# VectorE normalises every row, the choices are turned in one step, the last batch's sums get buffers of their own, and the tail is reordered

### Which function is being tuned?

```python
def layernorm(x):                       # over 128 features, eps 1e-5
    return (x - mean(x)) / sqrt(var(x) + eps)

def attention(xn):                      # 16 heads, F = 16, value width 8
    q, k, v = (heads(xn @ W) for W in (Wq, Wk, Wv))
    q, k = feature_map(q), feature_map(k)   # [1, x/2, outer(x,x)/(4*sqrt(2))]
    qkv = tril(q @ k.T) @ v
    denom = sum(q * cumsum(k), -1)
    return heads_joined(qkv / (denom + 1e-9)) @ Wo

def ffn(xn):                            # 8 experts of 64, two chosen per token, one shared of 128
    scores = sigmoid(xn @ gate_w.T + lb_bias)
    topw, topi = top_k(scores, 2); topw = topw / (topw.sum(-1) + 1e-8)
    out = 0
    for e in range(8):
        m = topi == e
        wmean = (topw * m).sum() / max(m.sum(), 1)      # one number per expert, over all tokens
        out += where(m.any(-1), mlp_e(xn) * wmean, 0)
    return out + mlp_shared(xn)         # mlp: silu(x @ gate.T) * (x @ up.T) @ down.T

out = x + attention(layernorm(x)) + ffn(layernorm(x))   # x: [16, 512, 128] float32
```

### What was edited?

ScalarE's normalising (`last_chunk`) goes, with the operand `shift`; VectorE normalises all four chunks. The transposes of batches 12 to 15 and the last quarter of the routing come one or two sections earlier. The choices of all batches are turned, copied and stored once, in iteration 1's section 8; VectorE starts the second half's choice ahead of the low parts of batch 2, and makes the second half's weights behind two tiles of iteration 2. Batch 15 gets buffers, semaphores and a bank of its own for its denominators, sums, reciprocals and output; in the tail its scan, reciprocal and attended values come earlier, the result of batch 14 later, and its attention part is added ahead of the last tile's down products. The core of the diff:

```diff
+        last_num, last_rec, last_att = (raw[:, n, :] for n in range(3))
+        last_den, last_denr = raw[:, 3, 0:S // OCT], raw[:, 3, S // OCT:2 * S // OCT]
+
+        last_den_in, last_num_in, last_recip_out, last_rec_in = (sem(n) for n in (
+            "last_den_in", "last_num_in", "last_recip_out", "last_rec_in"))
...
         def out_bank(b):
-            return x1 if is_last(b) else B_OUT[:]
+            return (x1, s1)[b - LAST[0]] if is_last(b) else B_OUT[:]
...
-            def store_choices(part):
-
-                sp.wait_ge(selT_ready, part + 1)
-                quads = slice(part * QUADS // HALVES, (part + 1) * QUADS // HALVES)
-                sp.dma_start(sel_d.rearrange("(q b) e (c p) -> (b e c) q p", b=4, p=P)[:, quads],
-                             selT[:, quads]).then_inc(sel_out, 16)
-                sp.wait_ge(sel_out, 16 * part + 16)
+            def store_choices():
+
+                sp.wait_ge(selT_ready, 1)
+                sp.dma_start(sel_d.rearrange("(q b) e (c p) -> (b e c) q p", b=4, p=P), selT[:]).then_inc(sel_out, 16)
+                sp.wait_ge(sel_out, 16)
...
+                        sums_in(NB - 1)
                     reciprocal_round(f)
                     residual(f)
-                if two:
-                    store_choices(1)
...
                 if isinstance(i, int) and i == NB:
-                    sums_in(NB - 1)
                     reciprocal_round(NB - 1)
                 if experts:
                     result_out(f, PIECES)
...
             def reciprocal_round(f):
+                last = very_last(f)
+                denr_at, rec_at, through = (last_denr, last_rec, last_recip_d) if last else (denr[:], rec[:], recip_d)
                 sp.wait_ge(recip_ready, f + 1)
-                sp.dma_start(recip_d.rearrange("h (k s) -> (h k) s", s=S // OCT), denr[:]).then_inc(recip_out, 16)
-                sp.wait_ge(recip_out, f * 16 + 16)
-                if not isinstance(f, int) or f > 0:
+                sp.dma_start(through.rearrange("h (k s) -> (h k) s", s=S // OCT), denr_at).then_inc(
...
-            def last_chunk(b):
-
-                act.wait_ge(shift_ready, 1 if b < X_GROUPS[3][0] else 2)
-                act.wait_ge(xt_ready, b - 3)
-                row = b * NC + NC - 1
-                nc.scalar.activation(xn[b % 4][:, NC - 1, :], xnT[:, row * D:row * D + D], ACT.Identity,
-                                     bias=shift[:, row:row + 1], scale=rstd[:, row:row + 1]).then_inc(xn_act, 1)
...
             def beside_second(k):
 
                 if k == 0:
                     transposed(10)
                     transposed(11)
-                    last_chunk(13)
                 elif k == 1:
                     sums_out_of_psum(0, 3)
                     quad_out(2)
-                    last_chunk(14)
+                    transposed(12)
+                    transposed(13)
                 elif k == 2:
                     logits_out(2)
-                    last_chunk(15)
+                    transposed(14)
+                    transposed(15)
                 elif k == 3:
-                    transposed(12)
-                    transposed(13)
                     v_out(1)
+                    quad_out(3)
                 elif k == 4:
                     sums_out_of_psum(1, 0)
-                    transposed(14)
-                    transposed(15)
+                    logits_out(3)
                 elif k == 5:
                     qk_hi(2, 0)
                     qk_hi(2, 1)
-                    quad_out(3)
                 elif k == 6:
-                    logits_out(3)
                     sums_out_of_psum(1, 1)
                 elif k == 7:
                     qk_hi(2, 2)
                     qk_hi(2, 3)
                 elif k == 8:
-                    choices_out(0)
+                    choices_out()
                 elif k == 9:
                     sums_out_of_psum(1, 2)
 
...
                     dve.wait_ge(xt_ready, b - 3)
-                for c in range(NC if b < FIRST_BY_ACT else CHUNKS):
+                for c in range(NC):
                     normalise_chunk(b, c)
 
             def six_and_seven(n):
 
-                if n % CHUNKS == 0:
-                    dve.wait_ge(xt_ready, 3 + n // CHUNKS)
-                normalise_chunk(6 + n // CHUNKS, n % CHUNKS)
+                if n % NC == 0:
+                    dve.wait_ge(xt_ready, 3 + n // NC)
+                normalise_chunk(6 + n // NC, n % NC)
...
             def choices_of_all():
...
                 first()
                 second()
                 token_counts()
+                route_weights(0)
+                first, second = choice(1)
+                first()
                 qk_lo(2, 0)
                 qk_lo(2, 1)
-                route_weights(0)
+                second()
                 qk_lo(2, 2)
                 qk_lo(2, 3)
-                first, second = choice(1)
-                first()
-                second()
                 shared_down()
                 copy_xv(2)
                 dve.wait_ge(qk_ps, 3 * 4)
                 split_x(3, xb_hi, xb_lo, xb_hi_ready, xb_ready)
                 scan(0)
-                route_weights(1)
...
                 hidden(1)
+                if first:
+                    route_weights(1)
                 reciprocal(f)
                 hidden(2)
...
                 a, b = LAST
                 scan(a)
+                reciprocal(a)
                 product(a, 0)
                 product(a, 1)
                 parts(a, 0)
                 product(a, 2)
                 parts(a, 1)
-                reciprocal(a)
                 product(a, 3)
                 parts(a, 2)
+                scan(b)
                 product(a, 4)
                 parts(a, 3)
+                reciprocal(b)
                 parts(a, 4)
                 numerator(a)
                 attended(a)
-                reciprocal(b)
-                dve.wait_ge(att_ready, a + 1)
-                scan(b)
                 product(b, 0)
                 product(b, 1)
                 parts(b, 0)
                 product(b, 2)
                 parts(b, 1)
-                result(a)
+                numerator(b)
                 product(b, 3)
                 parts(b, 2)
+                attended(b)
                 product(b, 4)
                 parts(b, 3)
-                numerator(b)
+                result(a)
                 parts(b, 4)
-                attended(b)
...
@@ -1416,42 +1408,39 @@
                     elif k == 1:
                         weighted(0, 3)
                         routing_logits(2)
+                        transpose_batch(12)
+                        transpose_batch(13)
                     elif k == 2:
                         transpose_logits(2)
+                        transpose_batch(14)
+                        transpose_batch(15)
                     elif k == 3:
-                        transpose_batch(12)
-                        transpose_batch(13)
                         values()
+                        routing_logits(3)
                     elif k == 4:
                         weighted(i, 0)
-                        transpose_batch(14)
-                        transpose_batch(15)
+                        transpose_logits(3)
                     elif k == 5:
+                        pe.wait_ge(logits_ready, QUADS)
                         projection(0)
                         projection(1)
-                        routing_logits(3)
                     elif k == 6:
-                        transpose_logits(3)
                         weighted(i, 1)
                     elif k == 7:
                         projection(2)
                         projection(3)
                     elif k == 8:
-                        choices(0)
+                        choices()
                     elif k == 9:
...
+                def choices():
+
+                    pe.wait_ge(sel_ready, HALVES)
...
                     elif k == 2:
                         gates(1)
-                        if first:
-                            choices(1)
...
                 gate(b, 4)
                 pe.wait_ge(silu_ready, b * TILES + 2)
                 up(b, 4)
-                pe.wait_ge(y_turned, a + 1)
-                for j in range(TILES):
+                pe.wait_ge(hid_ready, b * TILES + 2)
+                for j in range(TILES - 1):
                     down(b, j)
-                attention_out(b)
+                pe.wait_ge(att_ready, b + 1)
+                nc.tensor.matmul(out_bank(b), wo_s[:], last_att, start=False, stop=False, skip_group_check=True)
+                pe.wait_ge(hid_lo_ready, b * TILES + TILES)
+                j = TILES - 1
+                for n, (w, h) in enumerate(((wd_hi, hi_of(b, j)), (wd_lo, hi_of(b, j)), (wd_hi, lo_of(b, j)))):
+                    last = nc.tensor.matmul(out_bank(b), w[:, j, :], h, start=False, stop=(n == 2), skip_group_check=True)
+                last.then_inc(out_ps, 1)
```

(87 more changed lines are left out.)

36 lines of the change are left out of this document (16 added, 20 removed).

### What did one profiled run look like?

One profiled execution on the slowest core, in us unless ns is written; L12 is line 12 of the kernel. 1 busy time (PEld: TensorE's weight loads), 2 busy tenths in 40 slices (PEclk: granted clock), 3 DMA queues, 4 the chain that ended last, 5 costly groups with the idle time before them and its releaser, 6 DMA issues.

```text
span 607.4 us, 14184 instructions
## 1 busy us (share of the span) xinstructions
PE 572.7 (94%) x4334; PEld 338.6 (56%) x4334; DVE 412.1 (68%) x758; ACT 456.4 (75%) x604; POOL 254.5 (42%) x483
## 2 busy tenths in 40 slices
PE   9868886999999999999999999999999999999994
PEld 4434444656565555666566655556565665555562
DVE  7984659767577585757676675857575766748285
ACT  6678996758878787878787787878787877878432
POOL 1323574234444453444444444434444344435331
PEclk9889998899999999999999999999999999999998
DMA  3962136236656463636456564636364565636323
GB/s 106 342 210 100 35 110 195 70 115 165 169 160 175 139 185 102 157 103 179 138 163 171 158 177 127 169 113 159 118 179 139 162 173 154 181 122 144 58 61 68
DMA packets 119606, 87.34 MB, mean 144 GB/s; under 512 B 77792, under 2 KB 88416, under 8 KB 119008
## 3 DMA queue, kind: packets, MB, share of 16 engines
q1 hardware_dynamic: 118528, 86.93, 50.8%
q10 hardware_dynamic: 1056, 0.13, 0.1%
HBM read 27.14 MB, written 9.57 MB: 60 GB/s over the span
## 4 chain that ended last, share of the span: by engine, by line
PE 76%; issue 7%; ACT 7%; DVE 6%; DMA 2%; SPq 1%; POOL 1%; ACTq 0%; DVEq 0%; POOLq 0%
PE ps_av L1264 23%; PE ps_s L1236 15%; PE ps_x L1216 9%; PE ps_x L1284 9%; PE ps_x L1218 6%; PE ps_x L1217 6%; PE ps_x L1289 3%; ACT wts L528 2%; PE ps_x L1303 2%; PE ps_av L1177 2%; ACT sil L547 1%; DMA xnT<-in_x 1%; ACT xnT L487 1%; POOL wts L473 1%; ACT raw_sums L535 1%
## 5 line engine op out<-in xcount | busy, mean ns | idle before, releaser
L528 ACT ACTIVATE wts<-ps_s 128x1024 f32<-128x1024 f32 x320 | 312.0, 1027 | 44.1 <-PE ps_s L1236 42.1
L425 POOL TENSOR_SCALAR_AFFINE_SELECT wts<-wts 128x256 f32<-128x256 f32 x256 | 126.5, 517 | 149.6 <-ACT wts L528 147.8
L1264 PE MATMUL ps_av<-wts,v_padded 128*10 128x512 f32 (+3 forms) x2048 | 152.1, 438 | 1.6 <-ACT raw_sums L535 0.8
L1236 PE MATMUL ps_s<-q_stack,k_stack 64*128 64x512 f32 (+3 forms) x1024 | 125.2, 350 | 10.5 <-ACT wts L528 8.3
L1236 PEld LDWEIGHTS ps_s<-q_stack,k_stack 64*128 64x128 f32 x1024 | 79.7, 187 | 79.0 <-issue 42.9
L421 POOL TENSOR_SCALAR_AFFINE_SELECT wts<-wts 128x256 f32<-128x256 f32 x128 | 58.3, 455 | 139.1 <-ACT wts L528 136.8
L1264 PEld LDWEIGHTS ps_av<-wts,v_padded 128*10 128x10 f32 x2048 | 50.9, 92 | 88.6 <-issue 81.2
L535 ACT ACTIVATE raw_sums<-ps_av 128x512 f32<-128x512 f32 x64 | 38.3, 598 | 56.8 <-PE ps_av L1264 56.8
L862 DVE TENSOR_TENSOR sil<-sil,chosen 128x512 f32<-128x512 f32 x56 | 46.2, 825 | 40.6 <-ACT sil L547 40.6
L1216 PE MATMUL ps_x<-xa_hi,w_hi 128*128 128x512 f32 x157 | 69.5, 443 | 0.0
L854 DVE TENSOR_TENSOR qk_parts<-ps_x,qk_parts 128x512 fp32r<-128x512 f32 x60 | 38.6, 684 | 35.2 <-ACT qk_parts L553 35.2
(11 more groups left out here) (187 smaller groups left out, 708.4 us busy)
## 6 DMA issues: line engine op xcount, KB each, us to landing
q_stack<-qk_parts SPq DMA_DIRECT2D x96, 256.0 KB, 2.7
k_stack<-qk_parts SPq DMA_DIRECT2D x96, 256.0 KB, 2.6
chosen<-choices SPq DMA_DIRECT2D x30, 256.0 KB, 4.0
sums<-raw_sums SPq DMA_DIRECT2D x64, 72.0 KB
num<-sums SPq DMA_DIRECT2D x16, 256.0 KB, 3.4
rec<-recip SPq DMA_DIRECT2D x16, 256.0 KB, 3.5
xres<-in_x SPq DMA_DIRECT2D x64, 64.0 KB, 2.8
out<-y SPq DMA_DIRECT2D x62, 64.0 KB, 1.9
```

What stands on the lines that cost most here:

```text
L425: nc.gpsimd.affine_select(out=v, in_=v, pattern=[[0, 2], [1, P]], **keep).then_inc(masked, 1)
L528: nc.scalar.activation(wts[:, g % 2, j, :], ps_s[:, u % 2, :], ACT.Square, bias=1.0, scale=0.25).then_inc(squares_ready, 1)
L1236: last = nc.tensor.matmul(ps_s[:, u % 2, a * S + lo:a * S + lo + S - key * P], k_st[rows, 2 * g + k, key * P:(key + 1) * P], q_st[rows, 2 ...
L1264: last = nc.tensor.matmul(ps_av[32 * j:32 * j + VCOLS, key * P:S], vp[:, key, g * GROUP + j, :], w, start=(n == 0), stop=(n == 3))
```

### How fast was the old version?

| | |
|---|---|
| time, median of 3 runs | 607.94 us (605.69 to 608.01) |
| profiled execution: time, span | 609.09 us, 607.4 us |
| granted TensorE clock, mean | 0.983 |
| PE (TensorE) busy | 572.7 us, 94% |
| ACT (ScalarE) busy | 456.4 us, 75% |
| DVE (VectorE) busy | 412.1 us, 68% |
| POOL (GpSimd) busy | 254.5 us, 42% |
| chain of waits, by engine | PE 76%, issue 7%, ACT 7%, DVE 6%, DMA 2% |

### Faster or slower?

Change in run time: -1.1%.

The changed kernel takes 601.06 us (median, 601.03 to 601.88), against 607.89 us for the kernel before in the same comparison: a ratio of 0.9889, 95% interval 0.9866 to 0.9912. It is 6.8 us faster. The profiled execution took 601.06 us with a span of 599.3 us; the one of before took 609.09 us, 1.2 us above its median, so that the two traces lie 8.1 us apart.

What follows compares the result with a forecast made beforehand. The prediction took ScalarE as the bound from 50 us on and TensorE's wait for late VectorE as the third iteration's stall; 607.9 - 3.5 - 5 + 1 = 600.4 us, range 597.0 to 604.0.

Steps and rivals of the forecast that it cites:

- ScalarE as the bound of the first two iterations: Iterations beside token preparation: eight normalising activations leave full ScalarE, about 0.4 us apiece; VectorE adds nothing; 3.5 us gained.
- The stall in the third iteration: Third iteration's start: TensorE's 4.12 us wait for late VectorE and about 2 us of clock go; 6 us less, net 5.
- The step that was mis-sized: Third iteration: route_weights(1), moved behind two tiles, now delays the third product and gives back 1 us.
- The tail: After the last iteration: batch 14's later result delays stores and last residual, withholding TensorE's and VectorE's gains; about 1 us lost.
- way to the other side: Late residual costs 2 us, lower TensorE clock elsewhere 5, new route_weights(1) stall 3: 609.5 us; slower by over 0.5%: chance 0.02.

### Why was the prediction right in its sum, and where its terms were off?

The main cause of the 6.8 us is two gains of nearly equal size at the front, less a small loss at the end; the loop of 12 iterations in between is untouched. In the traces the third evacuation of iteration 1's weighted sums (ScalarE's copy out of PSUM) comes 4.56 us earlier, because ScalarE, full at that time, no longer normalises and the transposes behind it come earlier. From there to the last evacuation of iteration 2 another 4.46 us are gained, because TensorE no longer stands 4.12 us for VectorE. The tail is 0.91 us longer, because the result of batch 14 comes later and the last residual is loaded behind it. The prediction had 3.5, 5 and 1 of loss, and 600.4 us; 601.06 us was measured. That its sum is off by only 0.7 us is in part luck: the first term left something out and was too small, the second was too large.

ScalarE as the bound of the first two iterations: right, with a part left out. It said that twelve activations leave a full engine, eight of them worth 0.4 us each, 3.5 us in all, and that VectorE takes the chunks for nothing. With that move alone the kernel of before ran at a ratio of 0.9963 and reached iteration 1's third evacuation 3.24 us earlier. Of these, 2.66 us lie behind the second evacuation of iteration 0, where the eight activations are, 0.33 us for each; the rest is ahead of it, where five traces of one and the same code lie up to 1.46 us apart. The chain of waits of the kernel before, between 58 and 64 us, has 0.38 us for one:

```profile
60.42 0.38 ACT att L497
60.80 0.38 ACT num L497
```

By itself such an activation lasts 0.48 to 0.53 us; on a busy engine 0.38 us is the price, since each overlaps its neighbour by about 0.1 us. The Trainium skill (ScalarE: Activation LUTs, What ACT_TABLE_LOAD costs) gives a length-dependent cost, 93 ns more for each per-partition operand and an overlap of about 93 ns between neighbours. By that page an estimate for 128 elements and two such operands is 480 ns alone and 387 ns in a row, and the trace comes close, with medians of 483 to 518 ns and 0.38 us.

What the prediction passed over is the reordering around it, worth 1.4 us. From the fourth evacuation of iteration 0 to the third of iteration 1, the stretch in which the orders differ, the kernel before takes 26.39 us, with only the normalising moved 25.76 us, and the changed kernel 24.35 us. With the new order but ScalarE normalising it takes 27.37 us, as the transposes of batch 15 wait 1.88 us for ScalarE's chunk and the clock falls behind it. So the earlier transposes gain 1.41 us with VectorE ahead of them and lose 0.98 us with ScalarE: the two parts are worth more together than apart. As a whole that last kernel took 606.91 us (ratio 0.9984) and reached iteration 1's third evacuation 1.5 us later than the kernel before; but 2.11 us of its trace went to a lower clock in iteration 0, ahead of any difference in order.

The stall in the third iteration: right. It was said to come from VectorE being late, not from TensorE's own work, and to cost 4.12 us plus some 2 us of clock, 6 us in all. The traces show a lead that grows by 6.58 us from iteration 1's third evacuation (92.42 to 87.86 us) to iteration 2's first (115.69 to 104.55 us), with the granted clock at 1.00 instead of 0.66. Against the kernel with only the normalising moved, which has the same stall, it is 6.01 us.

Which of the three things that the change does there ended the stall is not settled. With the weights put back ahead of the first product no stall came back; with the choices in two steps again none came back either, and the single step was worth 0.1 us. So neither is needed while the others stay. The earlier choice seems to be enough alone: with the weights ahead of it the first product ended at 98.42 us, when TensorE came at 98.41 us to the place of the old second transposes. But moving the weights alone might have done nearly as much: in the kernel before they hold VectorE from 99.52 to 103.4 us, the product behind them takes 1.4 us, and TensorE was ready at 100.73 us. Both are estimates from traces; no run has the one or the other by itself.

The step that was mis-sized is what `route_weights(1)`, the making of the second half's weights, costs in its new place: 1 us was counted, 2.13 us measured (the lead falls from 11.14 to 9.01 us between the first and second evacuation of iteration 2). It holds VectorE from 100.30 to 103.86 us, between two tiles whose products TensorE's gates wait for, 0.87 and 1.26 us. With it back in its old place, ahead of the first product, the stretch from iteration 1's third evacuation to iteration 2's second is 2.11 us shorter. But in that run TensorE's clock fell to 0.50 ahead of the stretch, and the time was 601.36 us, the same.

The tail: right in sign and size, and in its main mechanism. It was said that what TensorE and VectorE gain is withheld, because the result of batch 14 moves behind three more VectorE steps and the queue issues its stores and then the last residual only behind it. It is six steps in the order, but the result comes 1.24 us later against iteration 15's last evacuation, where about 1.6 us had been counted. Against the same evacuation TensorE's last product ends 2.6 us earlier than before (27.5 us behind it instead of 30.1), and all of it is withheld: VectorE waits 3.03 us for the stores of batch 14 and the last addition then 1.63 us for the residual. The tail is 0.91 us longer than before, and with the old tail put back it is 1.2 us shorter. With the result alone moved up, the kernel took 599.35 us (ratio 0.9848 against 0.9889), and the tail, 0.84 us shorter, was as long as before the change, 35.73 against 35.66 us: the place of the result is the whole loss. A gain of 3 us had been expected of that; TensorE, idle for 2.23 us, ran its last products at half the clock and became the one waited for.

The profiled execution of the kernel before was 1.2 us above its median, which makes the terms of the traces add up to 8.1 us rather than 6.8. Where the surplus lies isn't shown, but two places are likely. In iteration 2 the kernel with only the normalising moved, which has the old order there, takes 48.56 us from mark to mark and the kernel before 49.12 us. And 0.50 us of the first term lie ahead of iteration 0's second evacuation, where traces of the same code differ by more. Without these two the terms add up to 7.0 us.

The prediction's way to the other side has a slip of no weight: its terms give 609.4 us, not 609.5.

### What carries over to other kernels?

Before an instruction is moved to a less busy engine, look at who waits for that engine next: behind iteration 0's second evacuation eight activations were worth 2.7 us by themselves and 4.1 us once the consumers were moved up too, and the consumers moved up without it lost time. Work that is put between two tiles of a pipeline costs there more than half its length, 2.1 of 3.6 us here, even when it leaves a worse place. When a stall goes away after three edits, putting back one at a time shows only which of them can be spared, not which one did it. In a tail, follow the in-order queue: the last load sat behind stores that sat behind a result, and the result's place, not the arithmetic, set the end.

### What did the hardware show?

TensorE's granted clock fell from 1.00 to 0.50 (2.4 to 1.2 GHz) in one kernel behind a gap of 1.24 us before the transposes of the choices, and stayed at 1.00 in another behind a gap of 1.26 us at the same place; the weighted sums behind it took 3.66 us and 2.34 us. In iteration 0, where the same two kernels run the same code, the first two groups of weighted sums took 2.92 and 4.03 us in the one, 3.92 and 2.34 us in the other. So one trace can give or take 1.3 us or more at such a spot, and variants that differ by less than 2 us are better compared between marks that have the same clock. The Trainium skill (TensorE: Matmul & The Clock Gate, Part 1: The HAM clock gate) says that half rate is the default, that activity lifts it, and that the point of the change varies from run to run. The two traces agree, with 0.50 and 1.00 behind nearly the same gap.

With every wait in the loop repeating, the iterations 3 to 14 took 33.54 us each in all traces, within 0.01 us, so that the lead at the end of iteration 2 (9.02 us) was the lead at the end of iteration 15 (9.01 us).
